# Storing the output in four transfers a chunk, with half of the last chunk's issued by ScalarE

**Trace summary.** One profiled execution on the slowest core, in us unless ns is written; L12 is line 12 of the kernel. 1 busy time (PEld: TensorE's weight loads), 2 busy tenths in 40 slices (PEclk: granted clock), 3 DMA queues, 4 the chain that ended last, 5 costly groups with the idle time before them and its releaser, 6 DMA issues.

```text
span 305.4 us, 9093 instructions; the slowest of 8 cores (303.3 to 305.4 us)
## 1 busy us (share of the span) xinstructions
PE 205.6 (67%) x3760; PEld 169.1 (55%) x3760; DVE 209.4 (69%) x517; ACT 127.5 (42%) x295; POOL 68.0 (22%) x123
## 2 busy tenths in 40 slices
PE   0000011029967389779366999999999989999990
PEld 0000011019956279658136997676899777499840
DVE  4999997846799999998989885648599223311100
ACT  2995111026997826365413500247962215221100
POOL 0888889980000100004012000032100000100000
PEclk9999999999999859769786999999999999999997
DMA  6897011010000000100002005200100000010001
GB/s 134 174 294 202 26 39 41 0 45 8 2 2 0 3 2 3 52 6 4 2 3 52 2 2 101 61 7 0 37 2 0 4 5 4 0 28 9 2 0 34
DMA packets 7401, 10.63 MB, mean 35 GB/s; under 512 B 2240, under 2 KB 4160, under 8 KB 7360
## 3 DMA queue, kind: packets, MB, share of 16 engines
q1 hardware_dynamic: 7360, 10.05, 13.4%
HBM read 9.26 MB, written 0.79 MB: 33 GB/s over the span
## 4 chain that ended last, share of the span: by engine, by line
PE 53%; DVE 5%; ACT 3%; issue 2%; POOL 1%; POOLq 0%; DVEq 0%; ACTq 0%
PE ps L1887 29%; PE ps L2074 10%; PE ps L2040 4%; PE ps L2014 2%; PE ps L2030 1%; PE ps L1996 1%; PE ps L2005 1%; DVE cv L1201 1%; PE ps L1957 1%; PE ps L1882 1%; PE ps L2031 1%; ACT xm L1823 0%; ACT arena L1802 0%; PE ps L1987 0%; DVE tab L1134 0%
## 5 line engine op out<-in xcount | busy, mean ns | idle before, releaser
L1887 PEld LDWEIGHTS ps<-x2T_sg,wgu 128*128 128x128 f32 x528 | 64.3, 199 | 6.7 <-issue 4.5
L1887 PE MATMUL ps<-x2T_sg,wgu 128*128 128x128 f32 x528 | 66.9, 284 | 0.8 <-ACT x2T_sg L1829 0.7
L1902 PE MATMUL ps<-tab 128*32 128x32 f32 x384 | 5.4, 214 | 49.0 <-DVE tab L1134 49.0
L2074 PE MATMUL ps<-wdn,hid 128*128 128x512 f32 x66 | 32.3, 605 | 0.0
L1902 PEld LDWEIGHTS ps<-tab 128*32 128x32 f32 x384 | 4.6, 125 | 49.7 <-DVE tab L1134 49.3
L1557 ACT ACT_TABLE_LOAD x22 | 28.2, 1283 | 1.1 <-PEq L2086 0.7
L1887 PE MATMUL ps<-xT,wqkv 128*128 128x128 f32 x192 | 27.9, 308 | 0.9 <-ACT xT L1670 0.9
L1887 PEld LDWEIGHTS ps<-xT,wqkv 128*128 128x128 f32 x192 | 26.7, 222 | 2.8 <-issue 1.4
L1526 POOL TENSOR_TENSOR stat<-stat,consts 128x1 f32<-128x1 f32 x6 | 3.8, 637 | 106.5 <-DVE stat L1190 106.4
L1838 ACT ACTIVATE x2T_sg<-ps 128x256 f32<-128x256 f32 (+1 forms) x18 | 6.6, 366 | 43.9 <-PE ps L1887 43.9
L1392 DVE TENSOR_TENSOR hid<-x2T_sg,ps 128x256 f32<-128x256 f32 (+1 forms) x18 | 7.1, 396 | 24.2 <-ACT x2T_sg L1838 24.0
(11 more groups left out here) (269 smaller groups left out, 469.5 us busy)
## 6 DMA issues: line engine op xcount, KB each, us to landing
wqkv<-in_wqkv SPq DMA_DIRECT2D x1, 2048.0 KB, 10.6
code<-in_dnp SPq DMA_DIRECT2D x5, 256.0 KB, 3.2
code<-in_gup SPq DMA_DIRECT2D x6, 192.0 KB, 3.6
wg<-in_wg SPq DMA_DIRECT2D x1, 1024.0 KB, 16.8
wo<-in_wo SPq DMA_DIRECT2D x1, 1024.0 KB, 6.9
out<-htok SPq DMA_DIRECT2D x24, 32.0 KB, 1.7
x2T_sg<-in_gus SPq DMA_DIRECT2D x24, 24.0 KB, 3.1
drdi<-in_dns SPq DMA_DIRECT2D x3, 128.0 KB, 4.0
```

Of the source, the lines that this page charges most:

```text
L1887: i = pe.matmul(dst, left(k), right(k), start=(k == 0), stop=(k == n - 1))
L1902: i = pe.matmul(out_[:, col:col + NB], left, right, start=True, stop=True)
L2074: i = pe.matmul(ps[:, 0, :], hid[:, k, :], wdn[:, k, :], start=(k == 0), stop=(k == KF - 1))
```

**Timings so far.**

| | value |
|---|---|
| time, median of 3 runs | 308.12 us (307.73 to 309.41) |
| time of the profiled execution | 307.15 us |
| its span, slowest core | 305.4 us (cores 303.3 to 305.4) |
| PE, DVE, ACT, POOL busy | 67%, 69%, 42%, 22% of the span |
| chain that ended last | PE 53%; DVE 5%; ACT 3%; issue 2%; POOL 1% |
| ScalarE's table loads | 22, mean 1283 ns |
| output stores | 24 issues by SyncE, 32 KB each |
| all data transfers | one hardware queue, issued by SyncE |

**Task.**

```python
def _L0_ffn_ref(x, ...):
    gate, up = (gate_up[..., :I], gate_up[..., I:])
    h = jax.nn.silu(gate) * up
    y = jnp.einsum('bsi,hi->bsh', h, w_down)
    rms = jnp.sqrt(jnp.mean(y * y, axis=-1, keepdims=True) + EPS)
    return y / rms
...
    h = h + _L0_ffn_ref(_layernorm(h, axis=-1), ...)
    return h                                  # (16, 192, 512) float32
```

**Change tried.** The stores of a chunk are four transfers of 32 rows (16 tokens of both images) instead of eight of 16 rows. For the last chunk SyncE issues the first two and ScalarE the other two, as its last instructions. The inverse root of the last chunk is made by ScalarE as `exp(-0.5 * ln(mean + eps))`, with the table that has both functions loaded before it waits for `y`; the first two chunks' roots stay on GpSimd. `exps_in` is a semaphore that nothing uses. The diff's core, with the lists of arguments left out:

```diff
@@ in program
-                 "offs": 4, "offs_rad": 4, "bias": 3 * H, "tiny": 5, "power_": 1}
+                 "offs": 4, "offs_rad": 4, "bias": 3 * H, "tiny": 6, "power_": 1}
...
+        def stored(c, s):
+            at_ = c * TC + s * SUB
+            return out[:, at_:at_ + SUB, :], htok[32 * s:32 * s + 32, c, :]
...
+        f_ln, f_rt, exps_in = sem("f_ln"), sem("f_rt"), sem("exps_in")
@@ pool_order
             root(1, 1)
             root(2, 1)
             down(1)
-            down(2)
@@ act_order
             hidden(2, 5)
             down(2)
+            send()
@@ SyncE
             def down(c):
                 sp.wait_ge(f_res, c + 1)
-                for s in range(NS):
-                    for b in range(B):
-                        t0, r0 = c * TC + s * SUB, 32 * s + SUB * b
-                        sp.dma_start(out[b, t0:t0 + SUB, :], htok[r0:r0 + SUB, c, :]).then_inc(f_out, 16)
+                for s in range(NS if c < NCH - 1 else NS // 2):
+                    sp.dma_start(*stored(c, s)).then_inc(f_out, 16)
...
-            sp.wait_ge(f_out, 16 * NS * B * NCH)
+            sp.wait_ge(f_out, 16 * NS * NCH)
@@ VectorE
             def down(c):
                 st = stat[:, c, 1]
-                dve.wait_ge(n_yr, 2 * c + 2)
+                if c < NCH - 1:
+                    dve.wait_ge(n_yr, 2 * c + 2)
+                else:
+                    dve.wait_ge(f_rt, 1)
                 dve.scalar_tensor_tensor(htok[:, c, :], ps[:, 0, :], st[:, 13:14], htok[:, c, :], ALU.mult, ALU.add).then_inc(f_res, 1)
@@ ScalarE
             def down(c):
                 st = stat[:, c, 1]
+                if c == NCH - 1:
+                    tables(EXPLN)
                 act.wait_ge(f_y, c + 1)
                 act.activation(junk, ps[:, 0, :], ACT.Square, accum_out=st[:, 12:13]).then_inc(f_sy, 1)
+                if c == NCH - 1:
+                    act.wait_ge(f_sy, c + 1)
+                    act.activation(st[:, 12:13], st[:, 12:13], ACT.Ln, scale=1.0 / C, bias=tiny[:, 5:6]).then_inc(f_ln, 1)
+                    act.wait_ge(f_ln, 1)
+                    act.activation(st[:, 13:14], st[:, 12:13], ACT.Exp, scale=-0.5).then_inc(f_rt, 1)
+
+            def send():
+                act.wait_ge(f_res, NCH)
+                for s in range(NS // 2, NS):
+                    act.dma_start(*stored(NCH - 1, s)).then_inc(f_out, 16)
@@ host constants
-        "tiny": tiled(np.array([EPS_L2, EPS_O, 0.0, math.log(0.25), 1.0])), "inverse_root": tiled(np.array([-0.5])),
+        "tiny": tiled(np.array([EPS_L2, EPS_O, 0.0, math.log(0.25), 1.0, EPS_YS])), "inverse_root": tiled(np.array([-0.5])),
```

More of the change, by code:

```diff
@@ L438, in pool_order, with act_order @@
             down(1)
-            down(2)
-        def act_order(exps_, sines, copies, squares, trig, sides, negate, square, start, evac, diagonal, normalise, take_, taken, keys, values, opened, norms, gates, decays, expand, split, turned, recur, output, attend, hidden, down):
+        def act_order(exps_, sines, copies, squares, trig, sides, negate, square, start, evac, diagonal, normalise, take_, taken, keys, values, opened, norms, gates, decays, expand, split, turned, recur, output, attend, hidden, down, send):
             diagonal(0)
@@ L1841, in down @@
                 st = stat[:, c, 1]
+                if c == NCH - 1:
+                    tables(EXPLN)
                 act.wait_ge(f_y, c + 1)
                 act.activation(junk, ps[:, 0, :], ACT.Square, accum_out=st[:, 12:13]).then_inc(f_sy, 1)
+                if c == NCH - 1:
[7 more added lines that the diff above has]
+                    act.dma_start(*stored(NCH - 1, s)).then_inc(f_out, 16)
             tables(EXPLN)
             act_order(exps_, sines, copies, squares, trig, sides, negate, square, start, evac, diagonal, normalise, take_, taken, keys, values, opened, norms,
-                      gates, decays, expand, split, turned, recur, output, attend, hidden, down)
+                      gates, decays, expand, split, turned, recur, output, attend, hidden, down, send)
         @block.tensor
```

**Forecast.** The prediction took one serial chain at the kernel's end, from last product to stores, as the bound; -2.65 (issuing) + 0.5 (landing) - 0.4 (root) = -2.55 us turned 308.12 into about 305.6 us, range 304.7 to 306.9 us.

**Outcome.** The edit cost 0.88% of the run time.

| | before | after |
|---|---|---|
| time, median of 15 runs | 307.83 us | 310.39 us |
| ratio, with its 95% interval | 1 | 1.0088 [1.0068, 1.0108] |
| profiled execution: time | 307.15 us | 310.21 us |
| its span, slowest core | 305.4 us | 308.4 us |
| end of ScalarE's accumulator read, median of the 8 cores | 297.06 us | 296.56 us |

The ratio leaves out executions in a slower state that any kernel of this chip can fall into (322.18 and 331.65 us of the kernel before), while the medians are of all 15. The last two rows hold the result. The root gives 0.43 us, the tail takes 3.2 us, and the sum is +2.8 us; the measured medians differ by 2.56 us. Up to the end of the products the two kernels differ by less than their own cores do: the read ends between 296.25 and 298.34 us before, and between 296.2 and 298.6 us after.

A forecast was written before the change was run, and what follows sets the result against it.

The forecast's parts named there:

- What bounds the kernel there: End of the kernel: one serial chain from TensorE's last product near 297.6 us to SyncE's stores, hidden by no other work.
- The root, -0.4 us: Last chunk's root: Ln and Exp on ScalarE with waits take 0.6 us instead of 1.02 us, gaining 0.4 us.
- The added table load: Before the last product: 1.28 us of loading fits in the 4.87 us for which ScalarE waits.
- The issuing, -2.65 us: Last chunk's stores: the last issue begins about 0.45 us after the first instead of 3.1 us, saving about 2.65 us.
- The landing, +0.5 us: After the last issue: four 64 KB stores together land 0.3 to 0.8 us later than 1.7 us; 0.5 taken.
- the estimate by size: Landing of the last stores, judged from 1.7 us for a 32 KB store and 3.2 us for a 256 KB load.
- The way to the other side: Last stores: ScalarE's first use of a transfer queue adds 3 us, giving about 308.6 us; no separate chance given.

**Why the prediction was wrong.**

The forecast was 305.6 us, faster by 2.5 us; the kernel took 310.39 us against 307.83 us, slower by 2.6 us.

**The main cause.** The new store names its destination as [2, 16, 512], images outermost, and such a transfer ran on two of the 16 DMA engines. The 256 KB of the last chunk then took 6.4 us from the first packet to the last (41 GB/s), with exactly two packets under way in 92% of that time, and the kernel ends only when they have landed. With that one description turned to [16, 2, 512], and the issuing, the source and the bytes left alone, the packets took 1.4 us, the time from VectorE's last operation to the end (the tail) fell from 8.45 to 3.39 us (means of the 8 cores), and the kernel ran at 0.9936 [0.9897, 0.9975] of the time of before instead of 1.0088. With the new stores alone put into the kernel before, all issued by SyncE, it ran at 1.0086 [1.0057, 1.0115].

The Trainium skill, "DMA: Bandwidth & Descriptors", section "Why a DMA increments its semaphore by 16 and not by 1", states it as a rule: the number of engines is the largest one up to 16 that divides the counts of the slowest dimension (other than 1) of both sides, and each engine that takes part ends with one write to the semaphore. For counts of 2 and 32 this gives 2 engines, for 16 and 32 it gives 16. The traces agree: beside its 2 KB rows a store has 2 small packets of 4 bytes in the one case and 16 in the other. No run here tries another count than 2 and 16. The page also has these be the lowest-numbered engines, which would make them the same two for every store and both queues; the trace agrees, with a share of 0.12 to 0.15 and two packets under way while both queues are at work.

**What bounds the kernel there: right.** The prediction took the last product, the square, the root, the add, the issuing and the landing as one serial chain that nothing hides. The tail is within 0.13 us the same on all cores of each run, and what it gains or loses is what the kernel gains or loses.

**The root, -0.4 us: right.** Measured -0.43 us on all cores, from 1.78 to 1.35 us for root and add; Ln 0.29 and Exp 0.20 us. The added table load ends 3.6 us before ScalarE needs it, as forecast.

**The issuing, -2.65 us: too large.** The prediction assumed that a store of twice the rows costs the same 0.44 us to issue. It took 0.62 us on SyncE (median of ten, against 0.42 us for a 16-row store), and ScalarE's first took 1.18 us on the slowest core and 1.45 us on four others. This is not the price of a first use: with the tokens outermost no issue of ScalarE took over 0.77 us. The last issue began 1.2 us after the first, not 0.45 us, against 3.16 us before: -1.96 us. Alone, this miss would have left the time in the forecast's range: -1.96 + 0.5 - 0.43 is -1.9 us, or 306.2 us.

**The landing, +0.5 us: the step that failed.** It was read off the kernel's rows by size, between 1.7 us for 32 KB and 3.2 us for a 256 KB load. But size was not what set the landing here: a 32 KB store of before has 16 rows outermost, the new store has 2 images outermost, and the prediction never asked over how many engines the new shape is dealt. From the last issue to the end of the span the changed kernel took 7.2 us (301.2 to 308.4 us) against 2.1 us before (303.3 to 305.4 us): +5.1 us. With this term the sum closes: -0.43 - 1.96 + 5.1 is +2.7 us, against +2.56 us between the medians. Where the stores were of [16, 2, 512], the estimate by size, 1.7 + 0.5 us, was good: 2.0 us a store on SyncE and 2.2 us on ScalarE.

**The way to the other side.** The prediction named ScalarE's queue as the risk, at 308.6 us. It was not that: with eight 16-row stores for the last chunk, of which ScalarE issued four, these landed in 1.8 us against SyncE's 1.6 us, and the kernel ran at 0.9934 [0.9904, 0.9965] of the time of before. With the four new stores all issued by SyncE the loss stood without any store of ScalarE's; sharing them between SyncE and ScalarE made the tail 0.43 us longer (8.45 against 8.02 us), and why two queues are slower there stays open.

**What the change would have been worth.** The shared issuing and the new root do pay once each store runs on 16 engines. Eight stores of 16 rows shared by SyncE and ScalarE (tail 3.57 us) and four of 32 rows with the tokens outermost (3.39 us) do nearly the same; both ran about 0.65% faster than the kernel before. The second writes the rows of a store in another order and only serves to measure; a source that fits it would need the tokens of the two images interleaved in the partitions, which wasn't tried.

**What to carry to other kernels.**

When transfers are merged, look at the outermost count of both sides and not only at bytes and row length: a merged index of 2 put in front took 14 of 16 engines away. The profile shows it before any wait does: count the small packets of a store (its packets less its rows), or see a DMA share that stands at k/16 for k engines (0.13 here for two). On the last store of a kernel it costs its full time, in the middle of this one nothing waited for it. Issuing the last stores from two engines gained 0.95 us of tail where each store ran on 16 DMA engines and lost 0.43 us where all ran on the same two.

**What the runs showed of the hardware.**

- Two DMA engines moved 256 KB in rows of 2 KB from SBUF to DRAM in 6.0 us fed by one queue (44 GB/s) and in 6.4 us fed by two (41 GB/s). The median row took 84 ns, which is about 24 GB/s for one engine; single rows took up to 0.43 us.
- The time to issue goes with the description: 0.58 to 0.59 us for [16, 2, 512] and 0.61 to 0.62 us for [2, 16, 512], both 64 KB, and 0.42 us for [16, 512] of 32 KB (medians on SyncE).
- Two queues side by side over 16 engines move the last 256 KB at up to 154 GB/s within one microsecond. The Trainium skill, "DMA: Bandwidth & Descriptors", section "Issuing engines are not separate DMA queues", says that issuing from several engines saves only the sequencer's time. The trace agrees in kind: the transfers are as fast as SyncE's alone (2.0 to 2.2 us against 2.0 us to landing), and what is saved is issuing, 2.45 us for four against 1.17 us for two. For these stores of 64 KB at the end of the kernel that is 0.95 us of a 4.34 us tail.
